# A graph network's deep layers: the variance product in two float32r parts in place of one in float32

## What was changed

The square is written twice by ScalarE, once as float32r (which rounds it to the upper part) and once as float32. VectorE subtracts the one from the other and writes the rest, the lower part, as float32r. TensorE multiplies both parts by a float32r copy of the matrix of 1/128 and sums the two products in PSUM. The number of columns is rounded up to an even one (425 becomes 426). The aggregate `y` has one buffer in place of two where there is a normalization. Two semaphores are new: one for the copied matrix, one for the lower part.

```diff
--- before.py
+++ after.py
@@ -5,6 +5,7 @@
 F32 = mybir.dt.float32
 I32 = mybir.dt.int32
 BF16 = mybir.dt.bfloat16
+F32R = mybir.dt.float32r
 ALU = mybir.AluOpType
 ACT = mybir.ActivationFunctionType
 AX = mybir.AxisListType
@@ -1248,7 +1249,8 @@
         CM, BIAS = BW, 64
         vecs = sb(tag + "_vectors", [128, nv * L])
         h = [sb(tag + "_scaled_nodes", [T, NS, D]), sb(tag + "_scaled_nodes_odd", [T, NS, D]) if tables is None else tables.room]
-        y = sb(tag + "_aggregate", [128, 2, CM])
+        Y = 1 if norm else 2
+        y = sb(tag + "_aggregate", [128, Y, CM])
         eps = sb(tag + "_eps", [128, 1])
         hp = pb(tag + "_node_psum", [128, 2, WIDE, D])
         op = pb(tag + "_out_psum", [128, 2, 512])
@@ -1257,11 +1259,15 @@
             yb = sb(tag + "_normed", [128, CM])
             wm = sb(tag + "_weight_means", [128, 2, L])
             sq = sb(tag + "_squares", [128, CM])
+            sq_high = sb(tag + "_squares_high", [128, CM], F32R)
+            sq_low = sb(tag + "_squares_low", [128, CM], F32R)
+            mean_r = sb(tag + "_mean_weights", [128, 128], F32R)
             mp = pb(tag + "_moments", [128, 2, 512])
         names = ("nodes_multiplied", "nodes_scaled", "block_summed", "block_read", "centring_step", "vectors_turned", "bias_mean_ready",
                  "vectors_ready", "squares_ready", "variance_ready", "deviation_ready", "block_normed", "log_ready", "block_out", "eps_ready")
         (s_hm, s_hs, s_bs, s_br, s_cs, s_vt, s_bm, s_vec, s_sq, s_vr, s_dv, s_nm, s_ln, s_out, s_e) = (
             c["sems"].take(f"{tag}_{n}") for n in names)
+        s_mr, s_lo = c["sems"].take(f"{tag}_mean_weights_ready"), c["sems"].take(f"{tag}_squares_split")
         blocks = [(l, b, SPANS[b][0], SPANS[b][1]) for l in range(depth) for b in range(NSP)]
         ended = (depth - 1) * NSP
         stores = nodes if tables is None else tables
@@ -1329,9 +1335,12 @@
 
             def variance(n):
 
-                cols = blocks[n][3]
-                pe.wait_ge(s_sq, n + 1)
-                nc.tensor.matmul(mp[:, 1, 0:cols], c["mean_w"][:, :], sq[:, 0:cols], start=True, stop=True).then_inc(s_vr, 1)
+                even = blocks[n][3] + blocks[n][3] % 2
+                if n == 0:
+                    pe.wait_ge(s_mr, 1)
+                pe.wait_ge(s_lo, n + 1)
+                nc.tensor.matmul(mp[:, 1, 0:even], mean_r[:, :], sq_high[:, 0:even], start=True, stop=False)
+                nc.tensor.matmul(mp[:, 1, 0:even], mean_r[:, :], sq_low[:, 0:even], start=False, stop=True).then_inc(s_vr, 1)
 
             if head is not None:
                 head.tensor_variance(pe, 1)
@@ -1407,7 +1416,7 @@
             act.wait_ge(s_vec, 1)
             for n, (l, b, c0, cols) in enumerate(blocks):
                 row = [vecs[:, r * L + l:r * L + l + 1] for r in range(nv)]
-                yk = y[:, n % 2, 0:cols]
+                yk = y[:, n % Y, 0:cols]
                 if not norm:
                     act.wait_ge(s_br, n + 1)
                     nc.scalar.activation(c["h_t"][:, c0:c0 + cols], yk, ACT.Relu, bias=row[0]).then_inc(s_out, 1)
@@ -1418,6 +1427,7 @@
                     continue
                 nc.scalar.preload_act_table_set(LOG_EXP)
                 act.wait_ge(s_br, n + 1)
+                nc.scalar.activation(sq_high[:, 0:cols], yk, ACT.Square, bias=row[0])
                 nc.scalar.activation(sq[:, 0:cols], yk, ACT.Square, bias=row[0]).then_inc(s_sq, 1)
                 branch.scalar_squares(act, n)
                 branch.scalar_deviation(act, n)
@@ -1438,6 +1448,8 @@
         def _(dve):
             vec = nc.vector
             vec.memset(eps[:, :], EPS).then_inc(s_e, 1)
+            if norm:
+                vec.tensor_copy(mean_r[:, :], c["mean_w"][:, :]).then_inc(s_mr, 1)
             if head is None:
                 dve.wait_ge(ly.s_w, ly.loads)
             else:
@@ -1482,10 +1494,15 @@
                 if n >= 1 and blocks[n - 1][0] + 1 < depth:
                     scale(blocks[n - 1][0] + 1, blocks[n - 1][1])
                 dve.wait_ge(s_bs, n + 1)
-                yk = y[:, n % 2, 0:cols]
+                yk = y[:, n % Y, 0:cols]
                 if not norm and n >= 2:
                     dve.wait_ge(s_out, n - 1)
+                if norm and n >= 1:
+                    dve.wait_ge(s_nm, n)
                 vec.tensor_tensor(yk, op[:, n % 2, 0:cols], c["dinv_b"][:, c0:c0 + cols], ALU.mult).then_inc(s_br, 1)
+                if norm:
+                    dve.wait_ge(s_sq, n + 1)
+                    vec.tensor_tensor(sq_low[:, 0:cols], sq[:, 0:cols], sq_high[:, 0:cols].bitcast(F32), ALU.subtract).then_inc(s_lo, 1)
                 if path is not None:
                     path.vector(dve, n)
                 if branch is not None:
```

## The program it belongs to

```python
def _layernorm(h, g, b):
    mu = jnp.mean(h, axis=-1, keepdims=True)
    var = jnp.mean(jnp.square(h - mu), axis=-1, keepdims=True)
    return (h - mu) * jax.lax.rsqrt(var + LN_EPS) * g + b
...
def layer(out, params):
    W, b, g, beta = params
    h = out @ W
    msg = h[row] * norm[:, None]
    agg = jax.ops.segment_sum(msg, col, num_segments=N) + b
    out = jax.nn.gelu(_layernorm(agg, g, beta), approximate=False)
    return (out, None)
out, _ = jax.lax.scan(layer, x, (conv_W, conv_b, ln_g, ln_b))
return out + identity
```

## Baseline

| | |
|---|---|
| time, median of 3 runs | 3386.99 us (3385.04 to 3388.22) |
| time of the profiled execution | 3393.63 us |
| its span in the profile | 3391.9 us |
| granted TensorE clock, mean over the span | 0.937 |
| TensorE busy | 3124.6 us, 92% |
| VectorE busy | 1349.3 us, 40% |
| ScalarE busy | 1381.1 us, 41% |
| GpSimd busy | 866.8 us, 26% |
| adjacency loads of the deep layers | 5625.0 KB each, median 16.2 us from issue to landing |

### One profiled run, no edit

The page is one execution under the profiler, slowest core; times in us unless marked ns, Lnnn a source line. Parts: engine busy times, 40 slices in busy tenths (PEclk is TensorE's granted clock), DMA queues, the critical chain, the costliest instruction groups (busy, mean ns, idle before and its releaser), DMA issues. The chain is left out here.

```text
span 3391.9 us, 43780 instructions
## 1 busy us (share of the span) xinstructions
PE 3124.6 (92%) x13945; PEld 2044.2 (60%) x13945; DVE 1349.3 (40%) x3224; ACT 1381.1 (41%) x2450; POOL 866.8 (26%) x935
## 2 busy tenths in 40 slices
PE   5888999968988897799999799999999999999998
PEld 4775555547877886577777555555555555555554
DVE  6991110125666667799999711101110000000012
ACT  4870000224555555788888522222222222222233
POOL 2000000027777770677777200000000000000000
PEclk8998999977787777899999899999999999999999
DMA  2556677623333330676666557666666767667674
GB/s 65 207 207 247 273 288 304 260 76 78 83 84 81 79 72 26 175 192 183 183 181 183 184 240 296 272 284 279 272 272 279 289 283 297 281 272 286 284 297 172
DMA packets 163325, 709.38 MB, mean 209 GB/s; under 512 B 36427, under 2 KB 129482, under 8 KB 150055
## 3 DMA queue, kind: packets, MB, share of 16 engines
q1 hardware_dynamic: 125964, 619.72, 46.6%
q0 software_dynamic: 33920, 84.12, 10.4%
q10 hardware_dynamic: 3224, 2.75, 0.3%
HBM read 658.10 MB, written 48.07 MB: 208 GB/s over the span
## 5 line engine op out<-in xcount | busy, mean ns | idle before, releaser
L1363 PE MATMUL deep_out_psum<-deep_adjacency,deep_scaled_nodes_odd 125*128 125x450 f32 (+1 forms) x1750 | 669.7, 537 | 0.0
L1363 PE MATMUL deep_out_psum<-deep_adjacency,deep_scaled_nodes 125*128 125x450 f32 (+1 forms) x1750 | 669.7, 537 | 0.0
L1603 POOL DMA_INDIRECT source_rows<-gat_source_rows,pair_src x416 | 415.4, 999 | 578.7 <-POOLq L62 452.2
L1363 PEld LDWEIGHTS deep_out_psum<-deep_adjacency,deep_scaled_nodes_odd 125*128 125x128 f32 x1750 | 328.4, 189 | 312.0 <-issue 312.0
L1363 PEld LDWEIGHTS deep_out_psum<-deep_adjacency,deep_scaled_nodes 125*128 125x128 f32 x1750 | 328.1, 189 | 310.7 <-issue 310.7
L2171 POOL DMA_INDIRECT near_room<-gate_source_rows,pair_src x416 | 398.6, 958 | 224.4 <-issue 126.2
L1421 ACT ACTIVATE deep_squares<-deep_aggregate,deep_vectors 128x450 f32<-128x450 f32 (+1 forms) x70 | 46.8, 668 | 618.0 <-DVE deep_aggregate L1488 618.0
L2216 PE MATMUL gate_core_psum<-edge_weights,edge_features_t 128*128 128x256 f32 x832 | 259.7, 393 | 39.5 <-ACT edge_features_t L2250 39.5
L1363 PE MATMUL gcn_out_psum<-adjacency_columns,gcn_scaled_nodes 125*128 125x450 f32 (+1 forms) x700 | 268.2, 537 | 0.0
L1499 DVE SCALAR_TENSOR_TENSOR deep_normed<-deep_aggregate,deep_vectors,deep_squares 128x450 f32<-128x450 f32 (+1 forms) x70 | 47.9, 684 | 531.8 <-ACT deep_squares L1429 531.8
L1641 PE MATMUL score_terms_psum<-ident,source_rows 128*128 128x128 f32 x416 | 144.8, 348 | 70.6 <-issue 54.1
(11 more groups left out here) (404 smaller groups left out, 4552.9 us busy)
## 6 DMA issues: line engine op xcount, KB each, us to landing
deep_adjacency<-adjacency SPq DMA_DIRECT2D x69, 5625.0 KB, 16.2
adjacency_columns<-adjacency SPq DMA_DIRECT2D x19, 5625.0 KB, 16.1
adjacency<-adjacency_columns SPq DMA_DIRECT2D x7, 5625.0 KB, 17.6
edge_features<-in_edge_attr_dram SPq DMA_DIRECT2D x416, 64.0 KB
att_node_rows<-pair_dst_rows SPq DMA_DIRECT2D x104, 125.0 KB
gate_node_rows<-pair_dst_rows SPq DMA_DIRECT2D x104, 125.0 KB
source_rows<-gat_source_rows,pair_src POOLq DMA_INDIRECT x416
near_room<-gate_source_rows,pair_src POOLq DMA_INDIRECT x416
```

Source lines behind the costliest of these rows:

```text
L1363: m = nc.tensor.matmul(op[:, n % 2, 0:cols], h[l % 2][:, s, :], ring[0:T, n % 2, s, 0:cols], start=s == 0, stop=s == NS - 1)
L1603: pool.indirect_dma_start(xj[:, b % HOLD, q, :], None, d["h_r"], bass.IndirectOffsetOnAxis(ap=c["pair_src"][:, b * PQ + q:b * PQ + q + 1], ...
```

## Measured

New time over old: 0.9939, so faster.

The kernel after takes 3363.42 us (median of 5 runs, 3362.07 to 3372.88) where the one before takes 3386.99 us (median of 5, 3384.68 to 3389.49). The ratio is 0.9939, with a 95% interval of 0.9926 to 0.9952: 0.5 to 0.7% faster, some 16 to 25 us; the medians are 23.6 us apart.

A forecast was written before the change was run, and what follows sets the result against it. The prediction took TensorE alone to bound the deep stage. It summed 3387 - 26 (products) + 2 (end) + 0.2 (start) to about 3363 us, said 3363.5 us, and gave a range of 3358 to 3374 us.

The forecast's parts named there:

- TensorE alone sets the pace: Deep stage: TensorE is busy 200.00 of 200 us, so shortening its stream shortens the kernel; other engines count only where it waits.
- A float32r product runs as one pass at the bf16 pace, 0.19 us for 450 columns: Variance products in 70 deep blocks: one column in 0.43 ns, two products 0.375 us in place of 0.75 us.
- The strongest way to the other side: Variance products: float32r runs as two passes at today's pace, 0.75 us more a block, about 3441 us; slower had chance 0.08.
- 26 us of saving: Deep stage: each of 70 blocks saves 0.375 us on its variance products, about 26 us together.
- a loss where passes change from one type to the other: Variance products: part of the gain may be lost at such changes; the range 3358 to 3374 us leaves room for it.
- Squares and subtraction lie in slack of 3.5 us: Deep blocks: both parts stand by about 2508.8 us, the product begins at 2512.27 us, so the additions are hidden.
- About 2 us at the end, 0.2 us at the start: Kernel's ends: VectorE holds output work for squares and subtraction, about 2 us; copying the weights costs some 0.2 us.

## Afterwards

### Why the prediction was right

The main cause is the price of the products on TensorE, which has no gap in the deep stage (from 1935 to 3320 us it is busy for 1385.00 of 1385 us, before and after). A float32 product of 447 columns costs it 0.748 us and a float32r product 0.200 us, so two of these in place of one of those save 0.348 us a block. Over the 69 blocks whose variance product falls into the stage that is 24.0 us: from the first adjacency product to the last, the stage took 1433.0 us before and 1409.0 us after. With the same split multiplied as float32 the kernel took 3444.16 us; with all additions, but one float32 product of the unsplit squares, it took 3385.67 us, against 3385.24 us for the kernel before in the same set of runs. So neither the split nor anything that came with it gained time.

Point by point:

- *TensorE alone sets the pace.* Right: taking out one float32r product of the two took a further 13.8 us off the stage, 0.200 us for each of the 69, just half the price of the pair. So all of it reached the length of the stage.
- *A float32r product runs as one pass at the bf16 pace, 0.19 us for 450 columns.* Right. No row had priced it; the forecast bounded it by a bf16 product's 0.43 ns a column and a float32 pass, and chose the first. Measured were 0.200 us for 447 columns, or 0.45 ns a column, and the price fell to 0.109 us a product when the columns were halved. The strongest way to the other side, two passes each and about 3441 us, is what the split in float32 did: 3444.16 us.
- *26 us of saving.* A little too large: 24.0 us were measured in the stage. Some 0.4 us of the gap is the 70th product, which comes behind the stage, and 0.2 us that nine of the other blocks have 425 columns. Most of the rest is 0.014 to 0.016 us on top of the bare stream in each float32r product: 447 columns at one in 0.417 ns (2.4 GHz) are 0.186 us, measured 0.200; 224 columns are 0.093, measured 0.109. The range of the forecast allowed for a loss where passes change from one type to the other. The loss went with the products instead: the pair lost 0.028 us a block, and with the upper part alone multiplied one product lost 0.014 us, though the changes of type were as many.
- *Squares and subtraction lie in slack of 3.5 us.* Right: both parts stood 3.3 us ahead of the first product, and with the additions alone the stage took 1433.0 us, as before.
- *About 2 us at the end, 0.2 us at the start.* Right: the output work that VectorE holds starts 1.9 us later behind the last block. In all, 2.4 to 2.5 us were added behind the last adjacency product in every kernel that had the additions; the other 0.6 us come after the last computation, and no run shows what causes them. At the start, the copy of the matrix took 0.23 us on VectorE; what that did to the time is lost in the scatter of several us ahead of the stage.

The timelines of the kernel's end show this. Before, VectorE went from the last block's read-out straight to the output rows (L1063):

```profile
3374.82 0.60 DVE L1488 TENSOR_TENSOR deep_aggregate<-deep_out_psum,dinv_all 128x425 f32<-128x425 f32 x1 [7.76 <-PE deep_out_psum L1363]
3375.34 0.55 DVE L1063 TENSOR_REDUCE out_feature_sum<-identity_psum 125x3 f32<-125x384 f32 x1
...
3386.67 0.69 DVE L1073 TENSOR_TENSOR out_nodes<-out_nodes,out_deviation 125x512 f32<-125x512 f32 x1 [0.60 <-ACT out_deviation L1051]
```

After, it waits for both squares and subtracts first, and the same row (now L1064) starts 2.4 us after the read-out began, not 0.5 us:

```profile
3342.06 0.60 DVE L1502 TENSOR_TENSOR deep_aggregate<-deep_out_psum,dinv_all 128x425 f32<-128x425 f32 x1 [7.77 <-PE deep_out_psum L1372]
3342.70 0.65 ACT L1430 ACTIVATE deep_squares_high<-deep_aggregate,deep_vectors 128x425 fp32r<-128x425 f32 x1 [7.76 <-DVE deep_aggregate L1502]
3343.26 0.63 ACT L1431 ACTIVATE deep_squares<-deep_aggregate,deep_vectors 128x425 f32<-128x425 f32 x1
3343.92 0.60 DVE L1505 TENSOR_TENSOR deep_squares_low<-deep_squares,deep_squares_high 128x425 fp32r<-128x425 f32 x1 [1.26 <-ACT deep_squares L1431]
3344.44 0.55 DVE L1064 TENSOR_REDUCE out_feature_sum<-identity_psum 125x3 f32<-125x384 f32 x1
...
3355.78 0.69 DVE L1074 TENSOR_TENSOR out_nodes<-out_nodes,out_deviation 125x512 f32<-125x512 f32 x1 [0.60 <-ACT out_deviation L1052]
```

From the start of VectorE's last row to the end of the span pass 3391.9 - 3386.67 = 5.2 us before and 3361.6 - 3355.78 = 5.8 us after; these are the other 0.6 us.

The sum with the measured terms, 3387 - 24.0 + 2.5, is 3365.5 us, where 3363.42 us were measured. The forecast of 3363.5 us was closer than its terms, and that much was luck: its saving was about 2 us too large, which the measured difference of 16 to 25 us between the two kernels is too coarse to tell.

The Trainium skill, "FP8 and Floating Point Precision", section "TensorE Precision Notes", says that a full float32 product takes four passes through the array and that a reduced one reads float32 cut to a shorter format. The trace agrees in size with four passes against one: 0.748 / 0.200 = 3.7, though it shows the float32 product as two instructions of 0.375 us for 450 columns. "TensorE: Matmul & The Clock Gate" of the Trainium skill, section "Back-to-back issue gap", gives an isolated product of N columns N / 2.4 + 2.5 ns at full clock; for 447 columns that is an estimate of 0.189 us, near the 0.200 us measured. By the same section of the Trainium skill, products of many columns follow each other faster than that in a stream, at about 131 ns for 512 columns; the trace differs, for here, in a stream without a gap, a product of 447 columns took 0.200 us.

### What to carry to other kernels

Where TensorE has no gap, a float32 product can be exchanged for two float32r products of an upper and a lower part at about half the price, provided that the other engines have slack for the split: here the second square and the subtraction, 1.3 us a block, still ended 3.3 us before their product. They cost time only at the end, where nothing was left to hide them: the output work started 1.9 us later. How much accuracy the split keeps was not measured. Price a change of operand type from a neighbouring product by its time per column, and check it by the length of the whole stage, divided by the products that really lie in it. A last block that is no longer followed by work may be better off without the split; that was not tried.

### What the runs showed of the hardware that was not expected

The record of a float32r product behind a float32 pass begins about 0.03 us after that pass began, and lasts 0.71 us at the median against 0.36 us for the next one. Starts and busy times around such a change of type misprice the product: 0.73 us by starts for a pair whose price was 0.400 us on average. A bf16 product behind a float32 pass showed nothing like it: in the gate stage before, its record began 0.43 us after the first of two float32 passes of 256 columns, their full price. The two float32r products each load the same 128x128 matrix, 0.19 us a load, and this did not set the price: with half the columns the second product held the engine for 0.11 us.
